# Layer 2 of a graph convolution: weighing and splitting gathered rows instead of one-hots, and a new division of the front groups

**Profiler page.** The page is one execution under the profiler, slowest core; times in us unless marked ns, Lnnn a source line. Parts: engine busy times, 40 slices in busy tenths (PEclk is TensorE's granted clock), DMA queues, the critical chain, the costliest instruction groups (busy, mean ns, idle before and its releaser), DMA issues. The chain is left out here.

```text
span 5322.4 us, 69886 instructions
## 1 busy us (share of the span) xinstructions
PE 4642.5 (87%) x25525; PEld 3808.7 (72%) x25525; DVE 2544.5 (48%) x5624; ACT 2203.3 (41%) x3514; POOL 2205.3 (41%) x2341
## 2 busy tenths in 40 slices
PE   7678898988999578878888888739999999999999
PEld 6666666777666476557776557738888888888888
DVE  7555566666333553111112112256666666666665
ACT  5544444544111362000000000047777777777777
POOL 1566666666666356666666666650000000000000
PEclk9888999999999789999898998879999999999999
DMA  5557775778755147556665556531111111011110
GB/s 169 154 182 236 252 248 187 241 226 274 241 198 201 59 152 254 202 177 219 202 224 199 194 193 212 179 114 29 33 33 32 32 25 30 27 32 33 33 28 14
DMA packets 591461, 767.86 MB, mean 144 GB/s; under 512 B 150928, under 2 KB 484219, under 8 KB 584718
## 3 DMA queue, kind: packets, MB, share of 16 engines
q1 hardware_dynamic: 328176, 378.73, 21.2%
q0 software_dynamic: 104016, 282.36, 16.8%
q10 hardware_dynamic: 158926, 102.28, 6.4%
HBM read 610.69 MB, written 139.88 MB: 141 GB/s over the span
## 5 line engine op out<-in xcount | busy, mean ns | idle before, releaser
L1067 PE MATMUL pf<-work 128*128 128x484 f32 (+4 forms) x3528 | 1242.0, 487 | 97.7 <-DMA work<-front 56.2
L1015 POOL DMA_INDIRECT wst<-h,src_col x1072 | 1049.5, 979 | 556.9 <-issue 285.4
L1067 PEld LDWEIGHTS pf<-work 128*128 128x128 f32 x3528 | 655.7, 198 | 413.9 <-issue 298.9
L2059 DVE TENSOR_TENSOR f_hl<-f_hf,f_hh 128x1024 fp32r<-128x1024 f32 (+1 forms) x400 | 479.7, 1199 | 635.0 <-ACT f_hf L1922 634.6
L1213 ACT ACTIVATE ah<-agg 128x1024 fp32r<-128x1024 f32 (+1 forms) x50 | 51.8, 1037 | 1701.6 <-DVE agg L1379 1205.7
L1915 ACT ACTIVATE f_hh<-f_p,f_sh,f_sc 128x512 fp32r<-128x512 f32 (+1 forms) x800 | 571.0, 767 | 396.7 <-PE f_p L2157 394.8
L1099 PEld LDWEIGHTS ps<-oh,wst 128*128 128x128 f32 x4288 | 567.4, 205 | 163.3 <-issue 120.3
L1099 PE MATMUL ps<-oh,wst 128*128 128x128 f32 x4288 | 587.9, 290 | 96.4 <-issue 54.5
L1015 POOL DMA_INDIRECT f_u<-h,src_col x528 | 515.9, 977 | 282.5 <-issue 139.7
L1015 POOL DMA_INDIRECT f_xr<-h,src_col x534 | 519.2, 972 | 264.0 <-issue 144.5
L1379 DVE TENSOR_TENSOR agg<-agg,ps 128x64 f32 (+27 forms) x374 | 98.2, 262 | 1043.5 <-remote 655.3
(11 more groups left out here) (281 smaller groups left out, 7590.2 us busy)
## 6 DMA issues: line engine op xcount, KB each, us to landing
work<-h SPq DMA_DIRECT2D x216, 512.0 KB
work<-front SPq DMA_DIRECT2D x50, 1024.0 KB
work<-front SPq DMA_DIRECT2D x50, 968.0 KB
front<-agg ACTq DMA_DIRECT2D x24, 1600.0 KB
work<-front SPq DMA_DIRECT2D x50, 576.0 KB
work<-front SPq DMA_DIRECT2D x50, 512.0 KB
front<-agg ACTq DMA_DIRECT2D x11, 2200.0 KB
wst<-h,src_col POOLq DMA_INDIRECT x1072
```

What stands on the lines that cost most here:

```text
L1015: g.indirect_dma_start(G[t % R], None, h_dram[layer], bass.IndirectOffsetOnAxis(ap=src_col[:, col:col + 1], axis=0)).then_inc(ga[t % R], 16)
L1067: ins = g.matmul(pF[:, k, 0:count * w].rearrange("p (s c) -> p s c", c=w), HB[a % 2][0:r, n, k * P:(k + 1) * P], x, start=b == 0, stop=b = ...
L2059: g.tensor_tensor(hlo[l][q % 2][:, :, 0:nn], hf[l][:, :, 0:nn], hhi[l][q % 2][:, :, 0:nn].bitcast(fp32), ALU.subtract).then_inc(f_lo[l], 1)
```

**Old kernel.**

| | before |
|---|---|
| time, median of 3 runs | 5328.36 us (5327.99 to 5339.04) |
| the profiled execution's own time | 5324.19 us |
| its span in the trace | 5322.4 us |
| mean granted TensorE clock, share of full speed | 0.939 |
| busy: TensorE, VectorE, ScalarE, GpSimd | 87%, 48%, 41%, 41% |
| sums of gathered rows, TensorE (L1099), 1900 to 3460 us | 574.08 us in 4064 records |
| bytes read and written in HBM | 610.69 MB, 139.88 MB |

**Reference program.**

```python
def _hconv(x, src, dst, ew, w1, b1, w2, b2, g, b):
    h = relu(x @ w1 + b1)
    msg = ew[:, None] * h[src]
    agg = segment_sum(msg, dst, num_segments=x.shape[0])
    h = agg @ w2 + b2
    return relu(_bn(h, g, b))

# x = x + gnn(layernorm(x)); gnn: two _hconv with batch norms, a residual
# x = x + ffn(layernorm(x)); ffn: 8 experts of three 256x256 products each, weighed by a softmax
```

**Change tried.**

- Groups: layer 1 makes the sheets of 112 front groups (sheet 3 has 13 segments in 7 runs, 308 columns instead of 484), behind 182 of its gathered groups; layer 2 makes sheet 4 of groups 112 to 131 (480 columns instead of 192), spread over gathered groups 6 to 119 instead of 0 to 19. Layer 1 gathers 279 groups instead of 271, layer 2 259 instead of 263.
- Layer 2's gathered rows: ScalarE multiplies a tile's rows by the edge weights and rounds to f32r (`upper_half`), VectorE takes weight times row minus that (`lower_half`), and TensorE multiplies an unweighted f32r one-hot by the two halves, eight matmuls a group, into [targets, 256]. ScalarE copies the sum out (`take_sums`), TensorE transposes it (`turn_sums`), and VectorE adds it to `agg` one group later.
- Layer 2's ring has 12 tiles, and a gather waits for `lower_half` instead of the sums; one-hots and halves have two groups of buffers.
- Layer 2's ScalarE program goes group by group; a segment is cleared in three parts behind three successive groups, two groups after the store of the segment that had its cells.
- The front rows of the index work in the first layer now take two blocks of 128.

```diff
-              (44, [(10, 2, 7), (1, 1, 7)]),
-              (48, [(4, 2, 7)])]
+              (44, [(6, 2, 7), (1, 1, 7)]),
+              (48, [(10, 2, 8)])]
...
-    FRONT_C = [3, 3]
+    FRONT_C = [3, 4]
...
-    HOT_Q = [194, 20]
-    ZERO_Q = [q + 5 for q in HOT_Q]
+    HOT_Q = [182, 120]
+    HOT_START = [0, 6]
+    ZERO_Q = [HOT_Q[0] + 5, HOT_Q[1] + 12]
...
-        R, RO = 16, 12
+        RING, RO = [16, 12], 12
...
                             if t % GT == 0 and t >= R:
-                                g.wait_ge(g_mm, E0 + t // GT - RG + 1)
+                                if layer == 0:
+                                    g.wait_ge(g_mm, E0 + t // GT - RG + 1)
+                                else:
+                                    g.wait_ge(g_lo, t // GT - RG + 1)
...
+                        def half_sums(q):                                   # TensorE
+                            wide = width(FGL[layer] + q)
+                            g.wait_ge(g_oh, E0 + q + 1)
+                            g.wait_ge(g_lo, q + 1)
+                            if q >= 1:
+                                g.wait_ge(g_out, q)
+                            for t in tiles_of[q]:
+                                onehot = OH_all[:, t % (HALF_G * GT), 0:wide]
+                                for n, x in enumerate((GH[t % (HALF_G * GT)], GL[t % (HALF_G * GT)])):
+                                    ins = g.matmul(pN[0:wide, :], onehot, x, start=t == tiles_of[q][0] and n == 0,
+                                                   stop=t == tiles_of[q][-1] and n == 1)
+                            ins.then_inc(g_mm, 1)
+                        def turn_sums(q):
+                            wide = width(FGL[layer] + q)
+                            g.wait_ge(g_out, q + 1)
+                            if q >= 1:
+                                g.wait_ge(g_add, E0 + q)
+                            for k in range(KC):
+                                ins = g.transpose(pT[:, k, 0:wide], sums[0:wide, k * P:(k + 1) * P], ident[0:wide, 0:wide])
+                            ins.then_inc(g_turn, 1)
                         for q in range(NQ):
+                            if halved:
+                                if q >= 1:
+                                    turn_sums(q - 1)
+                                half_sums(q)
+                            else:
+                                whole_sums(q)
...
+                        def upper_half(q):                                  # ScalarE
+                            for t in tiles_of[q]:
+                                g.wait_ge(ga[t % R], gathered_value(layer, t))
+                                if q >= HALF_G:
+                                    g.wait_ge(g_mm, E0 + q - HALF_G + 1)
+                                g.activation(GH[t % (HALF_G * GT)], G[t % R], ACT.Copy, scale=ew_col[:, col:col + 1]).then_inc(g_hi, 1)
+                        def take_sums(q):
+                            g.wait_ge(g_mm, E0 + q + 1)
+                            if q >= 1:
+                                g.wait_ge(g_turn, q)
+                            g.activation(sums[0:wide, :], pN[0:wide, :], ACT.Copy).then_inc(g_out, 1)
+                        def halved_program():
+                            ends = [hot_q[layer][seg_end(layer, m) - 1] for m in range(len(made))]
+                            clear_at = [0, 3] + [at + 2 for at in ends[:-2]]
...
+                            for q in range(NQ):
+                                take_sums(q)
+                                for m, at in enumerate(ends):
+                                    if at + 1 == q:
+                                        store(m)
+                                for m, at in enumerate(clear_at):
+                                    if at <= q < at + CLEARS:
+                                        clear_part(m, q - at)          # its first part waits for the store of m - 2
...
+                                if q + HALF_G < NQ:
+                                    upper_half(q + HALF_G)
...
+                        def lower_half(q):                                  # VectorE
+                            for t in tiles_of[q]:
+                                g.wait_ge(g_hi, t + 1)
+                                ins = g.scalar_tensor_tensor(GL[t % (HALF_G * GT)], G[t % R], ew_col[:, col:col + 1],
+                                                             GH[t % (HALF_G * GT)].bitcast(fp32), ALU.mult, ALU.subtract)
+                            ins.then_inc(g_lo, 1)
```

More of the change, by code:

```diff
@@ L50, in build @@
     FG = FGL[1]
+    FB = -(-FG // P)
+    FR = [min(P, FG - b * P) for b in range(FB)]
     seg_of = [k for k, (n, w, win) in enumerate(SEGS) for _ in range(n)]
@@ L140, in build, with most_of @@
     FREE_Q = [100, 0]
+    def most_of(f):
+        free = [N]
+        for layer, q in enumerate(f - first for first in FGL):
+            if q < ZERO_Q[layer]:
+                free.append(UPPER[layer] + (FREE_W[layer] if q >= FREE_Q[layer] and FREE_W[layer] else 0) - P)
+        return min(free)
+    most_at = sorted({0, NG} | {first + q for first, some in zip(FGL, zip(FREE_Q, ZERO_Q)) for q in some})
+    most_of_groups = [(lo, hi, most_of(lo)) for lo, hi in zip(most_at, most_at[1:])] + [(NG, GW, N)]
     with top:
@@ L240, in first_layer @@
                 YT = [sb(s, f"a_yt{i}", [P, KC, CH]) for i in range(2)]
-                H = [xr] + [sb(s, f"a_h{i}", [P, TPC, C]) for i in range(2)]
+                H = [sb(s, f"a_h{i}", [P, TPC, C]) for i in range(3)]
                 ST = [sb(s, f"a_st{i}", [P, TPC, 6]) for i in range(2)]
@@ L271, in first_layer @@
                 turns = [(what, list(range(lo, min(lo + per, GB))))
-                         for lo in range(0, GB, per) for what in ("src", "ew", "dst")] + [("front", [0, 1])]
+                         for lo in range(0, GB, per) for what in ("src", "ew", "dst")] + [("front", [b]) for b in range(FB)]
                 NT = len(turns)
@@ L543, in _ @@
+                                ins.then_inc(idx, 1)
+                                for b in range(FB):
+                                    ins = g.tensor_scalar(window_f[:, b * GT:(b + 1) * GT], tile_min[:, b * GT:(b + 1) * GT],
+                                                          low[:, b:b + 1], last[:, b:b + 1], ALU.subtract, ALU.min)
+                                ins.then_inc(idx, 1)
                                 g.wait_ge(idx, WINDOW)
-                                g.tensor_copy(window_i[0:FG, :], window_f[0:FG, :]).then_inc(idx, 1)
@@ L662, in _ @@
                                 g.wait_ge(idx, MIN)
+                                for b in range(1, FB):
+                                    g.transpose(side[0:1, b * P:(b + 1) * P], group_min[:, b:b + 1], ident[:, :])
                                 g.transpose(side[0:GB, 0:P], group_min[:, :], ident[:, :]).then_inc(side_p, 1)
@@ L668, in _ @@
                                 for n, row in enumerate((seg_row, last_row, win_row)):
-                                    ins = g.matmul(side[:, n:n + 1], row[:, :], ones_row[:, 0:1], start=True, stop=True)
+                                    for b in range(FB):
+                                        ins = g.matmul(side[:, n * FB + b:n * FB + b + 1], row[:, b * P:(b + 1) * P], ones_row[:, 0:1],
+                                                       start=True, stop=True)
                                 ins.then_inc(side_p, 1)
@@ L682, in _ @@
                                     g.wait_ge(idx, KEY)
+                                if what == "front":
+                                    b, r = bs[0], FR[bs[0]]
+                                    for n, row in enumerate((key_row, low_row)):
+                                        for j in range(GT):
+                                            ins = g.transpose(side[:, (n * GT + j) * P:(n * GT + j) * P + r],
+                                                              row[0:r, b, j * P:(j + 1) * P], ident[0:r, 0:r])
+                                    bs = []
                                 for n, gb in enumerate(bs):
                                     for j in range(GT):
[L685 to L688, removed]
+                                        ins = g.transpose(side[:, (n * GT + j) * P:(n * GT + j + 1) * P],
+                                                          srcbuf[:, gb, j * P:(j + 1) * P], ident[:, :])
                                 ins.then_inc(side_p, 1)
@@ L718, in gathered_value @@
         def gathered_value(layer, t):
-            return 16 * (layer * len(range(t % R, NTL[0], R)) + t // R + 1)
+            return 16 * (layer * len(range(t % RING[1], NTL[0], RING[0])) + t // RING[layer] + 1)
         NFL = [NHG * len(used) for used in USED]
@@ L759, in build @@
             cost = [363 + 153 * hot(layer, t)[4] for t in range(NHOT[layer])]
-            hot_q.append([sum(cost[:t]) * HOT_Q[layer] // sum(cost) for t in range(NHOT[layer])])
```

(52 more changed lines are left out.)

331 lines of the change are left out of this document (213 added, 118 removed).

**Outcome.** Slower: a run takes 4.2% more time than it did.

The changed kernel takes 5552.56 us (median; 5540.87 to 5573.98), against 5330.25 us (5320.68 to 5339.04) for the kernel before on the same chips: a ratio of 1.0425, with an interval of 1.0405 to 1.0445. It is slower by some 222 us. The profiled execution took 5561.67 us; its span is 5558.6 us, at a mean granted clock of 0.912 (before: span 5322.4 us, 0.939).

A forecast was written before the change was run, and what follows sets the result against it. It took TensorE's work to bound both aggregations. Layer 2 75 us less and layer 1 65 us less, against 5 us of index work, made about 135 us, less 5 for waits: 5200 us, range 5090 to 5310 us.

The forecast's parts named there:

- In both aggregations TensorE sets the pace: Both layers: GpSimd mostly waits for TensorE to free the ring, so TensorE's work per group counts, down to GpSimd's floor.
- Layer 2's sums, "194 us less": Layer 2, TensorE: f32r sums and transposing passes replace sums of 2.26 us a group, about 0.75 us less over 259 groups.
- Layer 1, "65 us less": Layer 1: fewer sheet columns save 63 us, 32 front tiles some 20 us; eight more groups cost 18 us.
- Four groups fewer, 23 us: Layer 2: gathering 259 groups instead of 263 saves 23 us.
- ScalarE's wait for stores, "64 us": Layer 2: ScalarE waits in order for a segment's store before clearing, 8 us for each of eight clearings, 64 us lost.
- The way to slower that it named: Chain through two buffers doesn't hide: 6.5 us a group instead of 5.3, about 5450 us; slower had chance 0.12.
- the floor: Layer 2: GpSimd's own work and issue, 4.97 us a group, 1287 us over 259 groups, as the least time.

**Why the prediction was wrong.**

**The step that failed: "In both aggregations TensorE sets the pace ... So TensorE's work per group is what counts".** The prediction read GpSimd's waits for TensorE as waits for TensorE's work. They are waits for TensorE's signal, which comes late while GpSimd issues gathers. Three numbers show it. (A group is 512 edges, whose rows GpSimd gathers into a ring of buffers; the sheets are the adjacency blocks that take the place of gathers for the first groups.) In layer 1 the sheets' matmuls went from 573.9 to 529.8 us, and the pace stayed at 6.03 and 6.02 us a group. In layer 2 the sums and transposing passes keep TensorE busy for 442 us where the sums of before took 590 us, and the pace went from 5.85 to 6.59 us a group, while TensorE idled for 481 us instead of 255. And with the gathers behind the first ring left out, the same changed layers ran at 4.62 and 4.53 us a group, with TensorE busy for 1088 of 1175 us: only there, of all these kernels, does TensorE's work set the pace.

In all kernels with gathers GpSimd has a steady part of 1.25 us a gather, 4.9 to 5.0 us a group, and stalls on top. Counting the idle times of GpSimd over 0.6 us in layer 2: 108 of them before, 243 us in all, 2.25 us each; after, 94, but 413 us in all, 4.39 us each. Divided by the groups that is 0.92 and 1.59 us, and with 5.0 us it gives 5.92 and 6.59 us, the measured paces within 0.1 us. The stalls grew by 413 - 243 = 170 us, where layer 2 lost 168 us. This is bookkeeping, as GpSimd either issues or stalls; what the stalls are made of tells the cause.

**The main cause of the measured outcome** is therefore the new way in which a slot of the ring comes free. Before, the sums' matmuls freed it; their signal came late, but nothing had to be done behind it. Now ScalarE's rounding of the weighted rows to an upper half and VectorE's subtraction, which leaves the lower half, free it, and both engines stand in order behind an instruction that waits for TensorE's late signal (ScalarE behind the copy of the sums, VectorE behind the one-hots). So the time that the copy, a clearing, the rounding and the subtraction take is added to the lateness. With this path alone undone and the new division kept, the kernel took 5372.32 us, 1.0082 of the time before; so the path costs some 180 us of the 222, and its undoing brings layer 2 back to 1536 us with 110 stalls of 248 us in all. The other 44 us go with the new division: in that kernel layer 1, with its eight more groups, was still 38 us longer than before.

The traces show it in the stalls themselves, split at the first signal of a group's sums that falls into a stall. Before, a gather went out 0.26 us behind that signal (27.7 us in all 108 stalls). After, such a signal falls into 73 of the 94 stalls, and from it to the gather there pass 2.97 us on average, 216.8 us in all (41 of the 73 hold a second such signal). What is left of the stalls hardly changed: 215 us before, 196 us after. So what grew is what lies behind the signal.

How much of these 180 us is shown in parts: giving the slots back tile by tile won some 46 us, and rounding ahead of the copy and the clearings some 15 us more, which is within the noise. The stalls went from 413 to 356, then to 330 us in all, and only by what lies behind the signal: 217, 160, 133 us, with 196, 196 and 197 us for the rest. Beginning the clearings later won some 20 us, by itself. The other 100 us or so no run divides. More buffers for the halves would have separated ScalarE and VectorE further from TensorE, but were not tried. The lower granted clock of layer 2 (0.84, against 0.91 before and 0.96 with no gathers) may have a part in it: in some stretches of layer 2 after, the sums' matmuls follow each other every 0.21 us, in others every 0.12 us. The same work of layer 2 kept TensorE busy for 1226 us at 0.84 and for 1088 us at 0.96, and TensorE idled for 481 us at 0.84. The lower clock goes with the longer idle times, and no run held it fixed.

**What it was not.** TensorE's wait for ScalarE's copy, once a group: with the transposing passes moved one group back this wait fell from 281.5 to some 81 us, and the time stayed at 5552.43 us. The shorter ring: with layer 2's sums done as before, twelve slots took 1.0087 and sixteen 1.0082 of the time before, and the changed kernel with eight slots instead of twelve took 5526.09 us. The bytes of the gathers: with an eighth of the channels 5544.93 us. Slower gathers beside a busier VectorE: VectorE was busy for 768 us of layer 2 instead of 335 us, and a gather held GpSimd for 0.95 us (median) in both.

**Term by term.**

- Layer 2's sums, "194 us less": TensorE's work did fall, by some 148 us at the lower clock (a group's sums and transposing passes took 1.71 us, where the prediction had 1.51 us), but off the path. The term was worth nothing.
- Layer 1, "65 us less": -63 for the sheets and -20 for the front tiles were worth nothing, for the same reason; the eight more groups were put at 18 us and cost 8 x 6.02 = 48 us, the price of a group of gathers. Layer 1 became 46.7 us longer.
- "Four groups fewer, 23 us": the right price for a group, but the gain did not show. With layer 2's sums done as before, its 259 groups took 1536 us and the 263 groups of before 1539 us, as the pace went from 5.85 to 5.93 us a group; why it did is open.
- ScalarE's wait for stores, "64 us": 69.2 us in the trace, but only some 20 us on the path; that the rest fell into waits for TensorE's late signal is likely and not shown.
- The way to slower that it named, "the chain of ScalarE, VectorE and TensorE through two buffers doesn't hide, 6.5 us a group, about 5450 us": this came, at 6.59 us a group, and layer 1's 46.7 us came on top where a gain had been put down. The chain alone isn't that slow: without gathers the same buffers and the same work took 4.53 us a group. It is slow behind late signals, of which the prediction said nothing. The prediction gave a slower kernel a chance of 0.12. It had the floor right (4.97 us a group of GpSimd's own work) and took everything above it for TensorE's work.

The trace before had a hint. In layer 2, ahead of half of its gathers, GpSimd waited for "remote" (the trace names no instruction that ended the wait) for 91.7 us and for a named instruction of TensorE for 19.3 us, and VectorE's additions waited for "remote" for 844.5 us in 132 waits. When the last record of the engine waited for lies long before the wait's end, its work isn't what is waited for. The program says whom these waits are for, TensorE; the trace says that its work had long ended.

**What to carry to other kernels.**

Before work is taken off an engine that others wait for, compare the end of its last record with the start of what waits for it: if there are microseconds between them, less work there may buy nothing, as here. To hide the lateness, or to make fewer of what causes it, was not tried. A slot that a slow producer needs should be given back by as short a chain as can be had, and not by engines that stand in order behind a wait of another kind; if it must be, give it back tile by tile, which won some 46 us here. An added group costs the pace of its layer, 6 us here, and not its matmuls.

**What the runs showed of the hardware.**

A signal of TensorE to another engine can arrive long after its matmul's recorded end while GpSimd issues indirect gathers. From that end to the start of the instruction that waits for a group's sums it was 2.6 to 4.0 us on average in both layers of both kernels (14.7 us at most for the copies of layer 2 after), against 0.40 to 0.47 us with no gathers. In the same stretches a subtraction of VectorE that waits for ScalarE's rounding starts 0.03 us after its end, and a gather that waits for VectorE's subtraction 0.27 us after (medians). The late signals fall together with GpSimd's issuing. Of those in layer 2 that ended a wait over 1.5 us after the matmul's end, about half (83 of 151 before, 39 of 89 after) arrived 1.3 to 2.7 us after the end of GpSimd's last gather; the number of bytes has no part in it (32 or 256 channels: 5544.93 and 5552.56 us). Why it is so stays open.

The Trainium skill (Perfetto Trace Analysis, "Tensor Engine Instruction (MATMUL, LD_WEIGHTS)") says that TensorE's recorded end is estimated from the instruction's size and SBUF's delay, and that the semaphore update is pushed only once PSUM has acknowledged all bytes. This case's traces with gathers agree that the recorded end isn't the signal; that the writing to PSUM is what takes longer is shown by no run here. With no gathers the signal stands 0.01 us (median) after the recorded end, so the estimate by itself doesn't make the microseconds.

A gather of 128 rows holds GpSimd for 0.95 us and 0.30 us of issue, 1.25 us, with 32 channels as with 256.
